# Two graph layers on one core: the queues of all engines rewritten for the pick stage, counts of block 0 in one run, eight slots of sign sums, weights split by VectorE

## The chip, the cores and the metric

The kernel runs on one core of a Trainium2 chip. The metric is the device time of one execution in microseconds (us). The engines work from queues of their own, each in the order in which its program is written, and wait for one another on semaphores. The text calls them by the profile's names: PE (TensorE), ACT (ScalarE), DVE (VectorE), POOL (GpSimd) and SP (SyncE, which here only issues DMA transfers).

## What is computed

`x` is 4096 x 256, `adj` a symmetric 4096 x 4096 matrix of 0 and 1 (some nodes have hundreds of neighbours, some a handful).

```python
def _L0_gnn_ref(x, real_edge_mask, fake_edge_mask, W1, b1, W2, b2):
    _, idx = jax.lax.top_k(fake_edge_mask.astype(jnp.float32), 16)   # the first 16 neighbours of a row
    res = jnp.sum(x[idx], axis=1) / 16
    h = jax.nn.relu((x + res) @ W1 + b1)
    return h @ W2 + b2

def _L1_gnn_ref(neuron_states, adjacency, Wq, Wk, Wv):
    q, k, v = (neuron_states @ w.T for w in (Wq, Wk, Wv))
    scores = jnp.where(adjacency.T, q @ k.T, -1e30)
    attn = jnp.where(adjacency.T, jax.nn.softmax(scores, axis=1), 0.0)
    return attn @ v

h = jnp.maximum(_layernorm(x), 0.0)
x = x + _L0_gnn_ref(h, adj, adj, W1, b1, W2, b2)
h = jnp.maximum(_layernorm(x), 0.0)
return x + _L1_gnn_ref(h, adj, Wq, Wk, Wv)
```

`top_k` over 0 and 1 takes the ones of a row from the left, and where a row has fewer than 16, the first columns that are zero.

## The kernel before

The 4096 nodes are eight blocks of 512. Layer 0 is done block by block, b = 0 to 7 (the pick stage), and layer 1, the attention, behind it over all blocks. The change touches the pick stage alone.

**Picking.** `picked` holds the adjacency of a block with the neighbours on partitions and the 512 nodes of the block in the free dimension: 32 tiles of 128 x 512 bytes, in eight chunks c of four tiles (`load_cols`, two blocks deep). `pick(b, c)` on DVE ANDs a chunk with a mask `near`, which is all ones where the neighbour lies within a node's reach, that is, before its 16th neighbour. `near` has two slots, so the mask of chunk c+2 waits for the pick of chunk c. `sum_picks(b, c)` on PE then adds the picked rows of h, as 16 matmuls of a high and a low half, into the PSUM tile `agg`.

**The reach.** For block 0 it comes from counts: `count_tile` on PE counts the neighbours so far with triangular matmuls into two alternating PSUM banks (`far`), and `near_first(c)` on ACT reads four such tiles and makes the mask. For the later blocks it comes from the rows of the adjacency, four row tiles k = 4(b-1) to 4(b-1)+3 for block b: `scan(k, 0..2)` on DVE makes running counts of a row tile (two scans of 1024 and two small operations, which give `pad` too), `sum_signs(k)` on ACT turns them into one sum of signs for each node in a slot of `spread` (four slots before), `turn_pads(b)` on PE transposes the pads into `far`, `pad_rows(b)` on DVE puts them into `picked`, `turn_reach(b)` on PE spreads the sums over `far`, and from then on `near_rows(b, c)` on ACT can make the masks of block b. While PE works on block b, these prepare block b+1. `turn_pads(b+1)` must wait for the last mask of block b, since that reads `far`, and `turn_reach(b+1)` for `pad_rows(b+1)`.

**The layer.** After the eight chunks of block b `add_self(b)` closes `agg`. `hid_high(b)` on ACT and `hid_low(b)` on DVE split it into two halves, and the next block's first `sum_picks` waits for `hid_low(b)`, since it overwrites `agg`. Within block b+1 stand the rest of block b's steps: `up_all`, `relu` (ACT, with a subtraction on POOL, L372), `down`, `add_residual`, `std_h`, `scale_h`, `relu_h`, `turn_h2`, `h_high`, `h_low`, `project_q`, `project_v`, `q_high`, `q_low`, `v_high`, `v_low`. POOL adds a bias to the next residual (L369).

**The order.** Nothing schedules: each engine's queue is written out by hand, so an instruction that waits holds up everything behind it on its engine. The rows of a later block are loaded by SP into a ring of three (`load_rows(k)` waits until row k-3 is counted), the weights by ACT's queue. In block 0 the layer norm `ln0` (statistics and scale on DVE, two blocks at a time, Relu and a cast to a high half on ACT) and `split_h` (DVE) make h. In block 7 ACT issues four mask loads (L887) ahead of `hid_high(7)`, each behind the landing of the one before.

In a steady block (b = 2 to 6) the loop of ACT ends like this, with the one of DVE beside it in the same manner:

```python
                h_high(b - 1)
                load_xres(b)
                if more:
                    near_rows(b + 1, 2)
                sum_signs(4 * b + 5)
                ...
                hid_high(b)
```

## Time and profile before

| what | value |
|---|---|
| median of 3 runs | 1259.11 us (1257.58 to 1262.02) |
| the profiled execution | 1259.55 us, of which the profile's span is 1257.8 us |
| PE busy | 1119.2 us (89%), 6933 matmuls |
| DVE busy | 876.7 us (70%) |
| ACT busy | 688.9 us (55%) |
| POOL busy | 353.4 us (28%) |
| mean granted clock of PE | 0.948 of full speed |

Busy shares are averages over a pick stage and an attention stage with different limits, so they say little by themselves. A granted clock of 1.0 is 2.4 GHz, and a stretch at the lower of the two levels, 1.2 GHz, pulls the mean of a longer stretch down. The tables below give times from the start of the span.

### The profile page before, as it was taken

To read this page: it belongs to the slowest core of one execution; us is meant where nothing else is said; L and a number is where in the kernel's file an instruction comes from. 1 tells how busy PE (TensorE), PEld (TensorE's weight loads), DVE (VectorE), ACT (ScalarE), POOL (GpSimd) and SP (SyncE) were. 2 spreads that over 40 slices of the span, in tenths; PEclk is the share of its full clock that TensorE was granted. 3 is DMA by queue.
4 is the path that set the end of the run, shared out by engine and by line. 5 is a ranking of instruction groups with operands and counts; after the bars stand their busy time and mean duration, and the time that the engine had idled before them with its cause. 6 is when DMAs were issued, how large, how long until landed. Compare 5 with 4: busy or idle time off the path is not lost.

```text
span 1257.8 us, 19702 instructions
## 1 busy us (share of the span) xinstructions
PE 1119.2 (89%) x6933; PEld 677.2 (54%) x6933; DVE 876.7 (70%) x976; ACT 688.9 (55%) x724; POOL 353.4 (28%) x188
## 2 busy tenths in 40 slices
PE   5577848787878798999899999999999999999988
PEld 1233524343434354545466666666666666666677
DVE  5646675656564642168988888988988988889870
ACT  5766465555555565154554655555546645655464
POOL 0002100111101012010443453444434434444455
PEclk8788979898889898999999999999999999999989
DMA  9212231313131300212100020110201200201010
GB/s 339 91 34 84 84 134 51 134 51 135 51 123 62 101 29 23 92 54 72 43 25 26 26 75 25 57 43 25 75 17 30 79 17 25 77 23 58 8 34 17
DMA packets 66649, 80.13 MB, mean 64 GB/s; under 512 B 4016, under 2 KB 50480, under 8 KB 66608
## 3 DMA queue, kind: packets, MB, share of 16 engines
q1 hardware_dynamic: 25200, 48.90, 11.7%
q10 hardware_dynamic: 41408, 30.68, 7.6%
q8 instruction: 26, 0.43, 0.1%
q14 instruction: 15, 0.12, 0.0%
HBM read 66.98 MB, written 12.58 MB: 63 GB/s over the span
## 4 chain that ended last, share of the span: by engine, by line
issue 69%; POOL 20%; PE 6%; ACT 3%; POOLq 1%; DVE 1%; ACTq 0%; DMA 0%; DVEq 0%
POOL region L384 16%; POOL region L372 2%; POOL region L369 2%; ACT v_lo L777 1%; PE ps L1299 1%; PE ps L1301 1%; PE ps L1300 1%; ACT region L795 1%; PE ps L1129 1%; PE ps L1074 1%; PE ps L1079 1%; PE ps L1077 0%; ACT region L782 0%; ACTq L900 0%; DMA region<-in_adj_cols 0%
## 5 line engine op out<-in xcount | busy, mean ns | idle before, releaser
L384 POOL TENSOR_TENSOR region<-region 128x1024 f16<-128x1024 f32 x128 | 291.7, 2280 | 405.7 <-ACT region L1034 405.6
L1129 PE MATMUL ps<-region 128*128 128x512 fp8e4 x1024 | 251.0, 406 | 63.7 <-DVE region L540 62.6
L1033 ACT ACTIVATE region<-region 128x1024 f16 (+1 forms) x128 | 135.2, 1056 | 292.1 <-DVE region L685 281.3
L1299 PE MATMUL ps<-v_hi,region 128*128 (+1 forms) x1024 | 281.0, 274 | 4.1 <-ACT region L1046 3.5
L1301 PE MATMUL ps<-v_hi,region 128*128 (+1 forms) x1024 | 280.6, 274 | 0.0
L1300 PE MATMUL ps<-v_lo,region 128*128 (+1 forms) x1024 | 279.9, 273 | 0.0
L1284 PE MATMUL ps<-region,kT_hi 128*128 (+1 forms) x1024 | 265.7, 381 | 8.9 <-DVE region L540 4.7
L1129 PEld LDWEIGHTS ps<-region 128*128 128x128 f16 x1024 | 104.9, 104 | 200.3 <-issue 97.5
L650 DVE SCALAR_TENSOR_TENSOR region<-region,ps 128x512 f32 (+2 forms) x256 | 168.5, 682 | 52.7 <-PE ps L1284 49.2
L663 DVE TENSOR_TENSOR region<-region 128x1024 f32<-128x1024 f32 x112 | 184.9, 1651 | 18.7 <-DVE region L650 13.3
L685 DVE TENSOR_TENSOR region<-region,ps 128x1024 f32 (+1 forms) x128 | 153.6, 1212 | 12.5 <-PE ps L1313 12.5
L1284 PEld LDWEIGHTS ps<-region,kT_hi 128*128 (+1 forms) x1024 | 99.9, 98 | 113.2 <-issue 12.7
L440 DVE TENSOR_TENSOR region<-region 128x512 uint32<-128x512 uint32 x64 | 44.0, 690 | 167.3 <-ACT region L808 143.8
L1284 PE MATMUL ps<-region,kT_lo 128*128 (+1 forms) x512 | 152.7, 379 | 0.0
L1034 ACT ACTIVATE region<-region 128x1024 f32 (+1 forms) x128 | 133.3, 1041 | 0.0
L897 ACT ACTIVATE region<-region 128x2048 uint8<-128x2048 uint8 x64 | 121.0, 1895 | 4.5 <-DVE region L650 3.4
L1299 PEld LDWEIGHTS ps<-v_hi,region 128*128 128x128 f16 x1024 | 100.3, 98 | 29.9 <-ACT region L1046 3.6
L1300 PEld LDWEIGHTS ps<-v_lo,region 128*128 128x128 f16 x1024 | 100.5, 98 | 23.7 <-issue 0.3
L369 POOL TENSOR_TENSOR region<-region 128x1024 f32<-128x1024 f32 x8 | 24.1, 3015 | 311.8 <-DMA region<-in_x 208.5
L1301 PEld LDWEIGHTS ps<-v_hi,region 128*128 128x128 f16 x1024 | 100.2, 98 | 13.5
L818 ACT ACTIVATE region<-region 128x2048 bf16<-128x2048 bf16 x28 | 53.5, 1911 | 90.8 <-DVE region L422 53.5
L372 POOL TENSOR_TENSOR region<-region 128x512 f16<-128x512 f32 x32 | 34.9, 1089 | 174.5 <-ACT region L830 174.5
(119 smaller groups left out, 1056.5 us busy)
## 6 DMA issues: line engine op xcount, KB each, us to landing
region<-in_adj_cols SPq DMA_DIRECT2D x64, 256.0 KB, 5.2
region<-in_adj ACTq DMA_DIRECT2D x64, 256.0 KB, 2.7
region<-in_adj SPq DMA_DIRECT2D x28, 512.0 KB, 3.4
x_scratch<-region ACTq DMA_DIRECT2D x8, 512.0 KB, 2.6
q_scratch<-region ACTq DMA_DIRECT2D x8, 512.0 KB, 2.8
region<-q_scratch SPq DMA_DIRECT2D x8, 512.0 KB, 4.3
region<-x_scratch SPq DMA_DIRECT2D x8, 512.0 KB, 3.5
out<-region SPq DMA_DIRECT2D x8, 512.0 KB, 3.1
```

Of the source, the lines that this page charges most:

```text
L384: nc.gpsimd.tensor_tensor(p_lo[:, slot], p_f[:, slot % 2], p_hi[:, slot], ALU.subtract).then_inc(p_ready, 1)
L650: nc.vector.scalar_tensor_tensor(ring_tile[:, n % RING * 2 + u, :], no_edge[:, jb % NMASK, 2 * (r % 2) + u], NEG, sc[:, bank, :], ALU.mult ...
L663: nc.vector.tensor_tensor(run_max, run_max, ring[:, n % RING], ALU.max).then_inc(maxed, 1)
L685: nc.vector.tensor_tensor(place, place, mc.unsqueeze(1).to_broadcast([P, 2, BLK]), ALU.subtract).then_inc(shifted, 1)
L897: nc.scalar.activation(slot, slot, ACT.Copy, scale=-1.0, bias=1.0).then_inc(flipped, 1)
L1033: nc.scalar.activation(p_hi[:, slot], place, ACT.Exp)
L1034: nc.scalar.activation(p_f[:, slot % 2], place, ACT.Exp).then_inc(exp_done, 1)
L1129: nc.tensor.matmul(agg[:, d, :], half[:, c * E + e, d * P:(d + 1) * P], picked8[:, b % 2, c * E + e, :], start=(first and e == 0 and half ...
L1284: last = nc.tensor.matmul(sc[:, bank, :], kT[s][:, d, bass.ts(tile, P)], q_in[:, i % 2, w, d, :], start=(n == 0), stop=(n == 5))
L1299: nc.tensor.matmul(acc[:, e, 0:D + 1], hi, v_hi[:, tile, 0:D + 1], start=first, stop=False)
L1300: nc.tensor.matmul(acc[:, e, 0:D], hi, v_lo[:, tile, :], start=False, stop=False)
L1301: last = nc.tensor.matmul(acc[:, e, 0:D + 1], lo, v_hi[:, tile, 0:D + 1], start=False, stop=final)
```

## The change

The same work is queued in another order on PE, ACT, DVE and SP. Four things go with it. In block 0 PE counts all eight chunks in one run ahead of the first `sum_picks`, and ACT reads them nearly without its layer norm in between. `spread` has eight slots in place of four, so that `sum_signs` of the next block need not wait until the four before are used. The high halves of the five weights are made by DVE (`tensor_copy`, a new instruction there) and no longer by ACT (`w_high`). And the scans of a row can be split around other work. SP's row loads are grouped to match (rows 7 to 10 behind the first block, then 11 to 15, 16 to 20, and so on; before, 7 to 12, then four at a time). Blocks 1, 2 and 3 have an order of their own, 4 to 7 share a loop. The diff, cut to its core:

```diff
-        spread = carve([E], F16, 2)
+        spread = carve([2 * E], F16, 2)
...
-                for k in range(7 if b == 1 else 4 * b + 5, min(4 * b + 9, (NB - 1) * E)):
+                for k in range(*{1: (7, 11), 2: (11, 16), 3: (16, 21)}.get(b, (4 * b + 5, min(4 * b + 9, (NB - 1) * E)))):
...
             def w_low(n):
+                dve.wait_ge(w_loaded[n], 16)
+                nc.vector.tensor_copy(w_split[n][0], w_f[n]).then_inc(w_hi, 1)
                 dve.wait_ge(w_hi, n + 1)
                 nc.vector.tensor_tensor(w_split[n][1], w_f[n], w_split[n][0], ALU.subtract).then_inc(w_lo, 1)
...
+            scan_all(8)
+            pick(2, 4)
+            pick(2, 5)
+            scan_all(9)
+            pick(2, 6)
+            pick(2, 7)
+            scan_all(10)
+            scan(11, 0)
+            scan(11, 1)
+            add_residual(1)
+            scan(11, 2)
+            pad_rows(3)
...
                 hid_low(b - 1)
                 q_low(b - 2)
                 v_low(b - 2)
+                pick(b, 3)
+                scan_all(4 * b + 2)
                 pick(b, 4)
-                scan_all(4 * b + 2)
                 pick(b, 5)
+                scan_all(4 * b + 3)
                 pick(b, 6)
-                scan_all(4 * b + 3)
+                scan(4 * b + 4, 0)
                 pick(b, 7)
-                scan_all(4 * b + 4)
-                add_residual(b - 1)
+                scan(4 * b + 4, 1)
+                scan(4 * b + 4, 2)
                 if more:
                     pad_rows(b + 1)
+                scan(4 * b + 5, 0)
+                add_residual(b - 1)
                 scale_h(b - 1)
...
                 if k < (NB - 1) * E:
                     act.wait_ge(counted, k + 1)
-                    if k >= E:
-                        act.wait_ge(reach_turned, k // E)
+                    if k >= 2 * E:
+                        act.wait_ge(reach_turned, k // E - 1)
...
             pe.wait_ge(masks_ready, 3)
-            for c in range(3):
+            for c in range(NB):
                 count_chunk(c)
-            for n in range(5):
+            count_total()
+            for n in range(NB):
                 sum_picks(0, FIRST[n])
-                count_chunk(n + 3)
-            count_total()
...
                 sum_picks(b, 2)
                 sum_picks(b, 3)
+                if more and b >= 4:
+                    turn_pads(b + 1)
                 if b == 1:
                     pe.wait_ge(w_lo, 4)
                 down(b - 1)
                 if b == 1:
                     weight_product()
-                if more and b > 1:
+                if b == 3:
                     turn_pads(b + 1)
+                if more and b >= 4:
+                    turn_reach(b + 1)
                 sum_picks(b, 4)
-                if more and b > 1:
+                if b == 2:
+                    turn_pads(b + 1)
+                if b == 3:
                     turn_reach(b + 1)
```

ACT's queue at the end of block 4, before. L851 is `h_high(3)`, L856 the load of a residual, L806 and L808 are a `near_rows`, L818 is `sum_signs(21)`, L823 `hid_high(4)`, L862 and L866 are `q_high(3)` and `v_high(3)`:

```order
L851 CAST kT_hi<-ps 128x2x512 [waits h2T_done]
L856 DMA region<-in_x 128x4x256 [waits x1_stored,h2_ready]
L806 ACTIVATE region<-ps,region 128x1024 [waits picks_ready,reach_turned]
L808 ACTIVATE region<-ps,region 128x1024
L818 ACTIVATE region<-region 128x2048 [waits reach_turned,counted]
L823 ACTIVATE region<-ps 128x1024 [waits agg_done]
L862 CAST region<-ps 128x1024 [waits q_stored,q_done]
L866 CAST v_hi<-ps 128x4x256 [waits v_done]
L806 ACTIVATE region<-ps,region 128x1024 [waits picks_ready,reach_turned]
L808 ACTIVATE region<-ps,region 128x1024
```

The same place in the changed kernel. L876 is `sum_signs(21)`, L914 the load, L909 `h_high(3)`, L864 and L866 a `near_rows`, L881 `hid_high(4)`, L920 and L924 `q_high(3)` and `v_high(3)`:

```order
L876 ACTIVATE region<-region 128x2048 [waits reach_turned,counted]
L914 DMA region<-in_x 128x4x256 [waits x1_stored,h2_ready]
L909 CAST kT_hi<-ps 128x2x512 [waits h2T_done]
L864 ACTIVATE region<-ps,region 128x1024 [waits picks_ready,reach_turned]
L866 ACTIVATE region<-ps,region 128x1024
L881 ACTIVATE region<-ps 128x1024 [waits agg_done]
L864 ACTIVATE region<-ps,region 128x1024 [waits picks_ready,reach_turned]
L866 ACTIVATE region<-ps,region 128x1024
L920 CAST region<-ps 128x1024 [waits q_stored,q_done]
L924 CAST v_hi<-ps 128x4x256 [waits v_done]
```

The last sum of signs of a block went from the place right ahead of `hid_high` to one ahead of `h_high`, and the mask of chunk 3 from behind `v_high` to behind `hid_high`.

DVE's queue at the same end of block 4, before. L557 is `h_low(3)`, L407 to L422 are the scan of row 21, L440 are picks (`cols_loaded1_2` names block 5's chunk 2), L540 is `hid_low(4)`, L562 `q_low(3)`:

```order
L557 TENSOR_TENSOR kT_lo<-ps,kT_hi 128x2x512 [waits h2T_hi]
L407 SCALAR_TENSOR_TENSOR region<-region 128x1024 [waits summed,rows_loaded0]
L411 SCALAR_TENSOR_TENSOR region<-region 128x1024 [waits dve_order]
L420 TENSOR_TENSOR region<-region 128x16 [waits dve_order,pads_turned]
L422 TENSOR_TENSOR region<-region 128x16 [waits dve_order]
L440 TENSOR_TENSOR region<-region 128x512 [waits cols_loaded1_2,near_ready]
L440 TENSOR_TENSOR region<-region 128x512 [waits cols_loaded1_3,near_ready]
L540 SCALAR_TENSOR_TENSOR region<-ps,region 128x1024 [waits hid_hi]
L562 TENSOR_TENSOR region<-ps,region 128x1024 [waits q_hi]
```

The same place in the changed kernel, where L413 to L424 are the rest of the scan of row 21, L441 picks, L562 `h_low(3)`, L545 `hid_low(4)` and L567 and L571 `q_low(3)` and `v_low(3)`:

```order
L413 SCALAR_TENSOR_TENSOR region<-region 128x1024 [waits dve_order]
L422 TENSOR_TENSOR region<-region 128x16 [waits dve_order,pads_turned]
L424 TENSOR_TENSOR region<-region 128x16 [waits dve_order]
L441 TENSOR_TENSOR region<-region 128x512 [waits cols_loaded1_0,near_ready]
L441 TENSOR_TENSOR region<-region 128x512 [waits cols_loaded1_1,near_ready]
L562 TENSOR_TENSOR kT_lo<-ps,kT_hi 128x2x512 [waits h2T_hi]
L441 TENSOR_TENSOR region<-region 128x512 [waits cols_loaded1_2,near_ready]
L545 SCALAR_TENSOR_TENSOR region<-ps,region 128x1024 [waits hid_hi]
L567 TENSOR_TENSOR region<-ps,region 128x1024 [waits q_hi]
L571 TENSOR_TENSOR v_lo<-ps,v_hi 128x1024 [waits v_hi_s]
L441 TENSOR_TENSOR region<-region 128x512 [waits cols_loaded1_3,near_ready]
```

The whole scan now stands ahead of the picks and of `h_low`, and the pick of chunk 3 behind `v_low`.

PE's queue in the middle of block 4, before: L1129 is a `sum_picks`, L1169 `down(3)`, L1099 `turn_pads(5)`, L1107 and L1111 are `turn_reach(5)`:

```order
L1169 MATMUL ps<-region 128x256 [waits act_lo]
L1169 MATMUL ps<-region 128x256 x47
L1099 MATMUL ps<-ident,region 16x128 [waits padded,near_ready,counted]
L1099 MATMUL ps<-ident,region 16x128 x3
L1129 MATMUL ps<-region 128x512 [waits picks_ready]
L1129 MATMUL ps<-region 128x512 x15
L1107 MATMUL ps<-ident,step 128x512 [waits padded,summed]
L1111 MATMUL ps<-ident,region 128x128 x8
```

The same place in the changed kernel, with L1176 for `turn_pads(5)`, L1246 for `down(3)`, L1184 and L1188 for `turn_reach(5)`, L1206 for a `sum_picks`:

```order
L1176 MATMUL ps<-ident,region 16x128 [waits padded,near_ready,counted]
L1176 MATMUL ps<-ident,region 16x128 x3
L1246 MATMUL ps<-region 128x256 [waits act_lo]
L1246 MATMUL ps<-region 128x256 x47
L1184 MATMUL ps<-ident,step 128x512 [waits padded,summed]
L1188 MATMUL ps<-ident,region 128x128 x8
L1206 MATMUL ps<-region 128x512 [waits picks_ready]
L1206 MATMUL ps<-region 128x512 x15
```

What lies between `turn_pads` and `turn_reach` was `sum_picks(4, 4)`, of 16 matmuls, and is now `down(3)`, of 48.

## Rows read from the trace of the kernel before

**Rows 1.** Busy time by stage: start and end, length, busy us of engines, PEclk, DMA.

```profile
0.00:104.17 104.17, 64.27 (x251) 24.86 (x252) 53.88 (x104) 66.15 (x97) 2.71 (x20) 0.82 0.48 160
104.17:175.05 70.88, 50.98 (x286) 27.31 (x287) 51.33 (x56) 43.06 (x52) 11.66 (x6) 0.86 0.21 69
175.05:429.04 253.99, 201.24 (x1093) 106.02 (x1093) 142.21 (x165) 140.33 (x164) 29.57 (x20) 0.90 0.28 95
302.01:365.97 63.96, 50.85 (x273) 26.65 (x274) 35.53 (x42) 35.14 (x41) 7.37 (x5) 0.90 0.26 90
429.04:483.70 54.66, 49.27 (x274) 26.03 (x274) 24.00 (x34) 31.57 (x37) 6.70 (x5) 0.94 0.08 30
483.70:536.43 52.73, 48.00 (x261) 25.39 (x261) 11.10 (x21) 19.01 (x25) 6.70 (x5) 0.95 0.22 70
536.43:1257.80 721.37, 705.47 (x4772) 467.58 (x4772) 594.17 (x601) 388.79 (x352) 296.09 (x132) 0.99 0.13 40
```

**Rows 2.** Timeline of PE in block 4: start, length, line, [idle before, releaser].

```profile
302.01 8.42 PE L1129 MATMUL ps<-region 128*128 128x512 fp8e4 x32 [8.48 <-DVE region L540]
310.27 5.38 PE L1150 MATMUL ps<-region 128*128 128x512 f16 x24
315.49 7.07 PE L1129 MATMUL ps<-region 128*128 128x512 fp8e4 x32
322.39 5.50 PE L1169 MATMUL ps<-region 128*128 128x256 f16 x48
...
336.40 0.59 PE L1107 MATMUL ps<-ident,step 128*128 128x512 f16 x1 [4.63 <-DVE region L458]
...
337.63 9.40 PE L1129 MATMUL ps<-region 128*128 128x512 fp8e4 x32
```

**Rows 3.** Timeline of all engines at the end of block 4.

```profile
351.54 3.01 POOL L369 TENSOR_TENSOR region<-region 128x1024 f32<-128x1024 f32 x1 [33.42 <-DMA region<-in_x]
...
352.44 4.25 DVE L411 TENSOR_TENSOR_SCAN region<-region 128x1024 bf16<-128x1024 uint8 x1
...
357.22 1.91 ACT L818 ACTIVATE region<-region 128x2048 bf16<-128x2048 bf16 x1 [6.25 <-DVE region L422]
...
359.13 1.00 ACT L823 ACTIVATE region<-ps 128x1024 f16<-128x1024 f32 x1
...
364.00 0.69 DVE L440 TENSOR_TENSOR region<-region 128x512 uint32<-128x512 uint32 x1 [6.21 <-ACT region L808]
364.61 1.22 DVE L540 SCALAR_TENSOR_TENSOR region<-ps,region 128x1024 f16<-128x1024 f32 x1
```

**Rows 4.** Groups of instructions in block 4: count, busy us, mean ns, idle before.

```profile
L411 DVE TENSOR_TENSOR_SCAN region<-region 128x1024 bf16<-128x1024 uint8 x4 | 11.3, 2826 | 0.1
L407 DVE TENSOR_TENSOR_SCAN region<-region 128x1024 bf16<-128x1024 uint8 x4 | 9.1, 2283 | 0.0
L808 ACT ACTIVATE region<-ps,region 128x1024 uint8<-128x1024 f32 x8 | 8.9, 1117 | 0.0
...
L818 ACT ACTIVATE region<-region 128x2048 bf16<-128x2048 bf16 x4 | 7.6, 1910 | 19.3 <-DVE region L422 10.1 <-PE ps L1111 9.2
L440 DVE TENSOR_TENSOR region<-region 128x512 uint32<-128x512 uint32 x8 | 5.5, 689 | 22.0 <-ACT region L808 22.0
```

**Rows 5.** Timeline of PE where blocks 1 and 2 begin.

```profile
104.17 8.35 PE L1129 MATMUL ps<-region 128*128 128x512 fp8e4 x32 [7.13 <-DVE region L540]
...
175.05 8.75 PE L1129 MATMUL ps<-region 128*128 128x512 fp8e4 x32 [16.16 <-DVE region L540]
```

**Rows 6.** Timeline of ACT in block 0: one layer norm, one reading of counts.

```profile
55.01 2.07 ACT L777 ACTIVATE v_lo<-kT_lo,region 128x256 f32<-128x256 f32 x4
...
66.25 1.27 ACT L795 ACTIVATE region<-ps,region 128x512 uint8<-128x512 f32 x2 [3.98 <-PE ps L1079]
```

**Rows 7.** Timeline of ACT at the end of block 7.

```profile
522.70 11.26 ACTq L887 DMA_DIRECT2D region<-in_adj  x4
534.00 1.02 ACT L823 ACTIVATE region<-ps 128x1024 f16<-128x1024 f32 x1 [10.85 <-DMA region<-in_adj]
```

More of the change, by code:

```diff
@@ L425, in scan_all @@
             def scan_all(k):
[L426 to L428 removed]
+                for n in range(3):
+                    scan(k, n)
             def pick(b, c):
```

263 lines of the change are left out of this document (158 added, 105 removed).

## Prediction

> **What bounds the kernel now.** I read the busy time by stage first. The attention stage runs from 536.43 us to the end of the span; PE is busy there for 705.47 of 721.37 us [rows 1], and the change does not touch it. The room is in the 536.43 us before: blocks 2 to 5 take 253.99 us, some 63.5 each, and PE is busy for 50.85 us of block 4's 63.96, DVE for 35.53, ACT for 35.14 [rows 1]. So no engine is full there; waits set the length. PE's timeline of block 4 names them. It waits 8.48 us for `hid_low` ahead of the first `sum_picks` and 4.63 us for `pad_rows` ahead of `turn_reach` [rows 2]: 50.85 + 8.48 + 4.63 = 63.96, the whole block. The waits cost twice. Two `sum_picks` take 6.90 us from start to start in the middle of the block (315.49 to 322.39), but 8.26 behind the first wait, and 9.40 against 7.07 behind the second [rows 2], and the mean granted clock of the block is 0.90 [rows 1]. Taking off those 1.4 and 2.3 us and about 0.6 on `turn_reach`, PE needs **46.5 us a block** when it does not pause.
>
> All engines at the end of block 4 show why `hid_low` is late. `hid_high` (L823) stands on ACT behind a sum of signs (L818) that waited 6.25 us for the scan of row 21, and `hid_low` (L540) on DVE behind the pick of chunk 3, which waited 6.21 us for its mask; that mask is made behind `v_high` [rows 3]. `agg` had been closed at about 352. Block 1 ends likewise with a wait of 16.16 us, block 0 with 7.13 [rows 5].
>
> **Block 4 in the new order.** Prices: a `sum_picks` 3.45, `up` 5.2, `down` 5.4 [rows 2]; a scan 2.28 + 2.35 + small ones = 5.1 (2.35 is the mean of the three undisturbed second halves), a mask two instructions of 1.1 that overlap a little, 2.0, a sum of signs 1.9, a pick 0.6 to 0.7 [rows 4]; halves 1.0 to 1.2 [rows 3]. I set 0 at the end of `add_self(b-1)`. `hid_high` follows at once, `hid_low` ends at 2.2, while PE projects until 5.3: the wait of 8.48 is covered. On ACT follow mask 3 (3.0), `q_high`, `v_high` (6.3), masks 4 (8.6) and 5 (10.6). Mask 6 waits for pick 4, which on DVE stands behind a scan: it ends at 15.8. Then a sum of signs (17.7), four `relu` at the pace of `up` (22.6) and mask 7 (24.6). PE has done two sums, `up` and two sums by 24.3, so `turn_pads(b+1)`, now ahead of `down`, waits 0.3. `pad_rows` follows at 28.5 on DVE, ahead of `down`'s end at 30.3, and `turn_reach` no longer waits. `add_residual` ends at 34, `relu_h` at 37, masks 0 and 1 of the next block by 41 and the last sum of signs by 43, all ahead of the end of `add_self` at 46.5, and `h_high` and `h_low` by 45.2. So blocks 5 and 6 take **46.8**. Block 4 gets its `hid_high` 2.9 late, behind `sum_signs(17)` and a mask, which makes mask 7 late by 1.6: **48.1**.
>
> **Blocks 1 to 3.** These have orders of their own, which I followed in the same way. Block 1 starts PE with two sums at the lower clock, 8.4 as now [rows 5]. The five new copies on DVE have no row; the nearest are the subtraction of the same size at 1.22 [rows 3] and, for a copy that would run faster, half of it. Even at 1.2 for the two large and 0.6 for the three small ones (4.2 in all) they end before pick 4 has its mask, so I take 0 and keep 4 for the range. PE closes `agg` 43.2 after its start, then waits 2 for the scan of row 7, which stands behind picks 6 and 7, and needs 6.4 more: **51.8**. In block 2 `relu` on ACT stands behind `sum_signs(8)`, which waits for a scan: `down` waits 3.9. `turn_pads(3)` needs the scan of row 11. DVE reaches its end 38.3 after the block's start (scan 8, two picks, scan 9, pick 6; pick 7 only at 24.8 behind its mask; scan 10, two thirds of scan 11, 3.3 of `add_residual`, the rest). PE is there at 32.2, so it waits 6.2; with 2.0 in small waits block 2 takes 46.5 + 12.1 = **58.6**. In block 3 PE waits 0.8 for row 15 and 2.3 for `pad_rows(4)`: **49.6**.
>
> **Block 7 and block 0.** In block 7 the scores wait for `hid_low(7)`, behind four mask loads of 11.26 us on ACT [rows 7] that the change does not move. From their start to the scores it is 536.43 - 522.70 = 13.7. PE reaches `turn_h2(6)` 34.7 after the block's start, the loads begin 1.6 later: 34.7 + 1.6 + 13.7 = **50.0**. In block 0 a read of counts is 0.64, a layer norm 2.07 and a cast of 1.0 [rows 6]. Chunks 0 and 1 are read by 14 as now, chunk 2 by 25, then ACT issues the weights until 32. The other five chunks, 20 tiles, go at 0.8 a tile (a read, and three matmuls of 0.22 from rows 2, in turn over two banks) or 1.3 at the lower clock, until 51. Behind them stand seven layer norms (21.7), four sums of signs (7.6) and a wait of about 4 for DVE's `ln0_b(4)`: 86. The last split, the last sums, the turns, a mask and the pick follow in DVE's queue, and block 1 begins at **95.8** against 104.17 [rows 5].
>
> **The sum.** Block 0: -8.4. Block 1: 51.8 for 70.88, -19.1. Blocks 2 to 5: 58.6 + 49.6 + 48.1 + 46.8 = 203.1 for 253.99, -50.9. Block 6: 46.7 for 54.66, -8.0. Block 7: 50.0 for 52.73, -2.7. Together -89.1. Two prices come on top. Behind the two long waits of block 2 PE falls to the lower clock again, which cost 1.4 and 2.3 each time above: +4. And a scan beside a POOL addition took 4.25 in place of 2.35 [rows 3]; in block 1 that scan, row 7, is on the path: +2. That leaves -83 against the profiled execution of 1259.55 (span 1257.8, median of the runs 1259.11): **1177 us**.
>
> The Trainium skill ("SBUF — State Buffer", section "SBUF: two separate sides") says that VectorE and GpSimd hold a shared port as an exclusive lock, so that the loser waits out the other's whole instruction. The rows bear it out: from the scan's start at 352.44 to the addition's end at 354.55 are 2.1 us, and the scan was 1.9 longer. By that rule the collision of row 7 could cost the whole 3.0 of an addition, and the sum would be 1178.
>
> **The rivals.** (1) *The chain of ACT and DVE keeps some wait in every block.* My block of 46.8 leaves `turn_pads` 0.3 late and little slack behind it. Block 6, which has two scans fewer, still takes 54.66 with PE at 49.27 [rows 1]; if blocks 3 to 6 stay at that, the sum is -8.4 - 19.1 - 4.4 - 9.3 - 9.3 - 8.4 - 0 - 2.7 = -62, **1198 us**. Against it: 35 us of work on DVE and on ACT fit into 47. (2) *Block 0 wins nothing*: the layer norms, which now start behind the counts, cost what the counts save, and block 2's wait is longer by the price of the copies: +8 and +4, **1189**. (3) *Slower.* `turn_pads(b+1)` ahead of `down` holds up PE where it did not before. It decides from 83/5 = 17 us more in each of blocks 2 to 6, which would need mask 7 at 41 instead of 24.6, for example because a row lands late and every scan, sum of signs and mask behind it slips; then **1262** or more. Against it: a row tile is asked for three scans ahead, and DMA is busy for 0.28 of blocks 2 to 5 [rows 1]. (4) *The waits only move*: `hid_high` stays late behind whatever ACT waits for, in all blocks, and block 0 pays its layer norms: **1258**. Against it: in the new order no sum of signs stands between `h_high` and `hid_high` from block 4 on. (5) Block 2's waits stay away, since the masks come earlier than I have them: **1165**.
>
> **Chances.** The forecast, within some 12 us of 1177, 0.66; (1) 0.16, (2) 0.08, (5) 0.05, (3) 0.03, (4) 0.02. The range from **1160** to **1199** takes in the forecast, (1), (2) and (5). A time within 0.3%, 1255.3 to 1262.9, is about what a measurement of this kernel can tell from no change: faster 0.95, same 0.02, slower 0.03.
>
> **What would show it.** Right: the wait of `sum_picks` for `hid_low` is gone from block 3 on, blocks 5 and 6 are 47 long at a granted clock near 1.0, block 2 is the longest behind block 1 and shows `turn_pads(3)` waiting for the scan of row 11, scores begin at about 453, and the attention stage keeps its 721. Wrong: blocks of 54 with PE waiting for a mask or for `relu`; block 1 beginning later than 104; a scan that waits for its row.

## The result, and the profile after

| | before | changed |
|---|---|---|
| median of the runs | 1260.13 us (1257.58 to 1262.02) | **1172.75 us** (1169.69 to 1176.93) |
| profiled execution, span | 1259.55, 1257.8 us | 1169.69, 1167.9 us |
| mean granted clock of PE | 0.948 | 0.983 |

The ratio is 0.931, with a 95% interval of 0.9272 to 0.9348. The forecast was 1177 us, with a range of 1160 to 1199.

The busy time by stage of the changed kernel answers to [rows 1]: start and end, length, busy us of PE, PEld, DVE, ACT and POOL, PEclk, DMA. The stretches are blocks 1, 2, 4 and 6 and the attention.

```profile
92.33:147.18 54.85, 50.63 (x286) 27.24 (x286) 46.03 (x50) 32.42 (x39) 11.20 (x6) 0.95 0.26 90
147.18:205.48 58.30, 51.22 (x274) 27.00 (x275) 42.16 (x48) 42.90 (x50) 7.05 (x5) 0.91 0.32 107
257.79:306.86 49.07, 46.41 (x276) 25.51 (x274) 36.88 (x42) 36.35 (x43) 9.04 (x5) 1.00 0.34 119
354.58:401.95 47.37, 46.34 (x276) 25.55 (x274) 26.63 (x34) 31.18 (x37) 7.09 (x5) 1.00 0.17 60
450.57:1167.90 717.33, 700.67 (x4772) 467.44 (x4772) 589.77 (x601) 388.44 (x352) 299.33 (x132) 1.00 0.13 40
```

Block 4 took 63.96 us with PE busy for 50.85 at a clock of 0.90; it now takes 49.07 with PE busy for 46.41 at 1.00. The work is the same: the 4.4 us that PE is busy for less are those at the lower clock. DVE and ACT do as much as before (36.88 and 36.35 against 35.53 and 35.14), in less time. So the gain of block 4 is waits taken out, and the clock that they cost.

PE's timeline shows which waits are left and which are gone. The first rows are the waits of blocks 1 to 3, with two rows beside them, and the last five are block 4 up to the first sums of block 5, the place of [rows 2]. L1206 is a `sum_picks`, L1176 `turn_pads`, L1184 the first matmul of `turn_reach`, L1246 `down`, L1266 `project_q`.

```profile
92.33 9.69 PE L1206 MATMUL ps<-region 128*128 128x512 fp8e4 x32 [4.22 <-DVE region L545]
...
140.49 0.39 PE L1176 MATMUL ps<-ident,region 128*16 128x128 f16 x4 [3.71 <-DVE region L424]
140.82 0.60 PE L1266 MATMUL ps<-kT_hi,region 128*128 128x512 f16 x2
...
170.48 8.22 PE L1246 MATMUL ps<-region 128*128 128x256 f16 x48 [3.71 <-POOL region L372]
...
185.31 0.39 PE L1176 MATMUL ps<-ident,region 128*16 128x128 f16 x4 [3.15 <-DVE region L424]
185.63 5.31 PE L1206 MATMUL ps<-region 128*128 128x512 fp8e4 x16
...
231.45 0.39 PE L1176 MATMUL ps<-ident,region 128*16 128x128 f16 x4 [1.13 <-DVE region L424]
...
237.64 0.59 PE L1184 MATMUL ps<-ident,step 128*128 128x512 f16 x1 [2.24 <-DVE region L459]
...
257.79 7.07 PE L1206 MATMUL ps<-region 128*128 128x512 fp8e4 x32
...
279.36 0.38 PE L1176 MATMUL ps<-ident,region 128*16 128x128 f16 x4 [2.38 <-issue]
280.02 5.51 PE L1246 MATMUL ps<-region 128*128 128x256 f16 x48 [0.28 <-POOL region L372]
285.37 0.38 PE L1184 MATMUL ps<-ident,step 128*128 128x512 f16 x1
...
306.86 7.07 PE L1206 MATMUL ps<-region 128*128 128x512 fp8e4 x32
```

The first two sums of a block took 8.42 behind a wait of 8.48 [rows 2]; they take 7.07 in blocks 4 and 5 and wait for nothing. `turn_reach` follows `down` at once where it waited 4.63. The wait of 16.16 where block 2 began [rows 5] is gone too, and block 1 now ends with 3.71 for the scan of row 7. The wait of 2.38 that the view calls "issue" ends when mask 7 is done on ACT (279.25).

All engines of the changed kernel, in two places. The first is the end of block 1: the scan of row 7 (L413, L422) beside POOL's addition (L369). The second is the end of block 4, the place of [rows 3].

```profile
135.72 2.34 DVE L413 TENSOR_TENSOR_SCAN region<-region 128x1024 bf16<-128x1024 uint8 x1
...
136.62 3.57 POOL L369 TENSOR_TENSOR region<-region 128x1024 f32<-128x1024 f32 x1 [26.57 <-DMA region<-in_x]
138.16 2.06 DVE L422 TENSOR_TENSOR region<-region 128x16 f32<-128x16 bf16 x1
...
296.22 1.91 ACT L876 ACTIVATE region<-region 128x2048 bf16<-128x2048 bf16 x1
...
301.81 1.02 ACT L881 ACTIVATE region<-ps 128x1024 f16<-128x1024 f32 x1 [0.67 <-PE ps L1216]
...
302.87 1.23 DVE L545 SCALAR_TENSOR_TENSOR region<-ps,region 128x1024 f16<-128x1024 f32 x1 [1.00 <-ACT region L881]
...
309.24 0.68 DVE L441 TENSOR_TENSOR region<-region 128x512 uint32<-128x512 uint32 x1
```

The last sum of signs (L876) is done 3.7 us before `agg` is closed, so `hid_high` (L881) waits for PE alone, `hid_low` (L545) follows it, and the pick of chunk 3 (309.24) comes 6 us behind.

### The profile page after: what moved, and what is told of

It reads as the page before. It is cut to its first block, busy times and chain, and to the rows that moved or that the text cites. A ratio compares the mean times of both kernels' runs of the same rounds, so it can differ in the third digit from the quotient of the medians.

```text
span 1167.9 us, 19698 instructions
## 1 busy us (share of the span) xinstructions
PE 1096.9 (94%) x6933; PEld 672.1 (58%) x6933; DVE 881.9 (76%) x981; ACT 684.5 (59%) x719; POOL 359.5 (31%) x188
## 4 chain that ended last, share of the span: by engine, by line
issue 66%; POOL 22%; PE 6%; ACT 2%; DVE 2%; POOLq 1%; ACTq 0%; DMA 0%; DVEq 0%
POOL region L384 17%; POOL region L372 3%; POOL region L369 2%; PE ps L1380 1%; PE ps L1382 1%; PE ps L1381 1%; PE ps L1151 1%; ACT v_lo L835 1%; ACT region L853 1%; PE ps L1206 1%; PE ps L1156 1%; PE ps L1154 1%; DVE region L473 0%; DVE region L413 0%; DVE region L466 0%
## 5 line engine op out<-in xcount | busy, mean ns | idle before, releaser
L384 POOL TENSOR_TENSOR region<-region 128x1024 f16<-128x1024 f32 x128 | 295.0, 2305 | 399.4 <-ACT region L1111 399.3
L1365 PE MATMUL ps<-region,kT_hi 128*128 (+1 forms) x1024 | 262.9, 379 | 7.7 <-DVE region L707 4.0
L1206 PE MATMUL ps<-region 128*128 128x512 fp8e4 x1024 | 232.8, 385 | 12.2 <-DVE region L466 7.3
L720 DVE TENSOR_TENSOR region<-region 128x1024 f32<-128x1024 f32 x112 | 179.3, 1601 | 20.2 <-DVE region L707 14.8
L1206 PEld LDWEIGHTS ps<-region 128*128 128x128 f16 x1024 | 100.4, 99 | 134.2 <-issue 11.6
L1111 ACT ACTIVATE region<-region 128x1024 f32 (+1 forms) x128 | 133.3, 1041 | 0.0
L441 DVE TENSOR_TENSOR region<-region 128x512 uint32<-128x512 uint32 x64 | 50.5, 797 | 70.4 <-ACT region L866 59.7
L369 POOL TENSOR_TENSOR region<-region 128x1024 f32<-128x1024 f32 x8 | 20.4, 2548 | 239.0 <-DMA region<-in_x 145.3
L372 POOL TENSOR_TENSOR region<-region 128x512 f16<-128x512 f32 x32 | 41.4, 1304 | 157.7 <-ACT region L888 157.3
L1365 PEld LDWEIGHTS ps<-region,kT_lo 128*128 (+1 forms) x512 | 50.1, 98 | 60.4
```

What stands on the lines that cost most here:

```text
L384: nc.gpsimd.tensor_tensor(p_lo[:, slot], p_f[:, slot % 2], p_hi[:, slot], ALU.subtract).then_inc(p_ready, 1)
L720: nc.vector.tensor_tensor(run_max, run_max, ring[:, n % RING], ALU.max).then_inc(maxed, 1)
L1111: nc.scalar.activation(p_f[:, slot % 2], place, ACT.Exp).then_inc(exp_done, 1)
L1206: nc.tensor.matmul(agg[:, d, :], half[:, c * E + e, d * P:(d + 1) * P], picked8[:, b % 2, c * E + e, :], start=(first and e == 0 and half ...
L1365: last = nc.tensor.matmul(sc[:, bank, :], kT[s][:, d, bass.ts(tile, P)], q_in[:, i % 2, w, d, :], start=(n == 0), stop=(n == 5))
```

## The experiments

Lengths of blocks 1 to 7 and the beginnings of block 1 and of the attention, in us, each from one profiled execution; medians and ratios (with 95% intervals, against the kernel before on the same chip) from the runs.

| kernel | block 1 at | 1 | 2 | 3 | 4 | 5 | 6 | 7 | attention at | median | ratio |
|---|---|---|---|---|---|---|---|---|---|---|---|
| before | 104.17 | 70.88 | 62.96 | 64.00 | 63.96 | 63.07 | 54.66 | 52.73 | 536.43 | 1260.13 | 1 |
| changed | 92.33 | 54.85 | 58.30 | 52.31 | 49.07 | 47.72 | 47.37 | 48.62 | 450.57 | 1172.75 | 0.9310 [0.9272, 0.9348] |
| four slots | 91.56 | 57.27 | 59.23 | 52.38 | 49.06 | 47.72 | 47.38 | 48.28 | 452.88 | 1175.80 | 0.9331 [0.9311, 0.9350] |
| tail undone | 92.48 | 56.03 | 59.40 | 52.34 | 55.80 | 54.44 | 53.02 | 51.03 | 474.54 | 1194.79 | 0.9482 [0.9456, 0.9508] |
| block 0 undone | 101.48 | 56.05 | 59.40 | 52.11 | 50.29 | 47.72 | 47.37 | 48.83 | 463.25 | 1185.30 | 0.9407 [0.9388, 0.9425] |
| weights on ACT | 90.78 | 57.08 | 58.29 | 52.09 | 49.07 | 47.72 | 47.37 | 48.19 | 450.59 | 1173.62 | 0.9324 [0.9296, 0.9352] |
| before + eight slots | 105.33 | 70.96 | 62.87 | 64.11 | 64.04 | 62.97 | 54.72 | 52.07 | 537.07 | 1256.57 | 0.9980 [0.9967, 0.9993] |
| before + tail | 105.53 | 71.07 | 54.45 | 53.42 | 52.69 | 53.27 | 46.75 | 48.23 | 485.41 | 1206.35 | 0.9584 [0.9569, 0.9599] |
| + pads | 103.45 | 71.06 | 50.79 | 49.21 | 49.21 | 49.21 | 46.27 | 48.21 | 467.41 | 1191.04 | 0.9456 [0.9435, 0.9477] |
| + end of block 1 | 104.81 | 55.04 | 67.09 | 49.21 | 49.22 | 49.22 | 46.27 | 48.10 | 468.96 | 1191.20 | 0.9447 [0.9425, 0.9469] |
| + relu first | 105.44 | 55.19 | 61.62 | 49.21 | 49.21 | 49.21 | 46.28 | 48.86 | 465.02 | 1186.11 | 0.9399 [0.9365, 0.9433] |
| late residual | 92.55 | 54.45 | 56.99 | 52.11 | 50.69 | 47.72 | 47.37 | 47.84 | 449.72 | 1172.39 | 0.9296 [0.9274, 0.9319] |
| four waits out | 90.98 | 51.48 | 55.23 | 52.27 | 49.06 | 47.72 | 47.38 | 47.63 | 441.75 | 1162.38 | 0.9228 [0.9216, 0.9241] |
| two more waits | 90.65 | 51.47 | 55.91 | 55.27 | 47.72 | 47.72 | 47.38 | 48.19 | 444.31 | 1164.99 | 0.9244 [0.9220, 0.9268] |

### Eight slots of the sums of signs: taken away, and alone

```diff
-        spread = carve([2 * E], F16, 2)
+        spread = carve([E], F16, 2)
...
-                    if k >= 2 * E:
-                        act.wait_ge(reach_turned, k // E - 1)
+                    if k >= E:
+                        act.wait_ge(reach_turned, k // E)
```

> The changed kernel with four slots of sign sums again (a sum of signs of the next block waits for turn_reach before it), all else as changed. Theory, that the order of the queues makes the gain: in the changed order turn_reach stands right behind down, at 286.03 us in block 4, and sum_signs(20), which ran at 283.30, would start at 286.1 and end at 288.0; ACT waits for the statistics until 289.51 anyway, so nothing comes later. Same time, within 1 us; blocks 5 and 6 stay at 47.4 to 47.7. Rival, that the eight slots make the gain, since ACT before waited 9.2 us a block for turn_reach at this place: some 3 to 5 us in each of blocks 3 to 6, 12 to 20 us slower.

The second run is the kernel before with the same edit the other way round.

> The kernel before with eight slots of sign sums and nothing else changed. Theory, that the order makes the gain: the sum of signs that waited 9.2 us for turn_reach runs early, and with it the standard deviation, which then waits for its statistics alone, 4 us earlier; but the masks of the next block still wait for turn_reach and hid_low for the sum of signs at the end. Same time within 0.3%, blocks of 63 to 64 us. Rival, that the slots matter: 4 us in each of blocks 2 to 5, 16 us faster.

Blocks 3 to 6 are the same within 0.15 us in both pairs, and neither median moves by more than 0.3%. So the slots carry little or nothing in either order. ACT did wait 9.2 us of a block for `turn_reach` in the kernel before [rows 4], but nothing that PE waits for hung on that. Blocks 1 and 2 of the first run are 2.4 and 0.9 longer, but not by the slots (block 2 is 59.40 in tail undone, which has all eight). For block 1, PE behind the same wait of 3.71 shows why (timeline of PE, four slots):

```profile
139.66 0.59 PE L1176 MATMUL ps<-ident,region 128*16 128x128 f16 x4 [3.71 <-DVE region L424]
140.18 1.03 PE L1266 MATMUL ps<-kT_hi,region 128*128 128x512 f16 x2
```

Two matmuls of `project_q` took 0.60 in the changed kernel's profile and take 1.03 here: in one execution PE was at 2.4 GHz behind this wait, in the other at 1.2.

### The tail order: undone, and alone

"Tail" is the order at the end of a block: the last scan and its sum of signs ahead of `h_high` and `h_low`, mask 3 behind `hid_high` and pick 3 behind `v_low`. Undone in blocks 4 to 7 of the changed kernel (ACT's sum of signs; mask 3 and DVE's part likewise):

```diff
-                if b >= 4:
-                    sum_signs(4 * b + 5)
...
                 h_high(b - 1)
...
                 if more:
                     near_rows(b + 1, 2)
+                if b >= 4:
+                    sum_signs(4 * b + 5)
```

> The changed kernel with the end of a block in the old order, in blocks 4 to 7 alone: the scan of row 4b+5 behind h_low, its sum of signs right ahead of hid_high, mask and pick of chunk 3 as before. Theory, that the wait for hid_low at the block's end was most of what a steady block lost: PE waits about 8.5 us for hid_low ahead of blocks 5 and 6 and 5 ahead of block 7, and the lower clock behind each wait costs 1.4 more: 26 us slower, about 1199. Rival, that the wait only stands where something else would wait (masks, relu, POOL): blocks of 50 to 51, 10 us slower.

Alone, in blocks 2 to 7 of the kernel before (ACT's part):

```diff
+                sum_signs(4 * b + 5)
+                load_xres(b)
                 h_high(b - 1)
-                load_xres(b)
                 if more:
                     near_rows(b + 1, 2)
-                sum_signs(4 * b + 5)
...
                 hid_high(b)
+                if more:
+                    near_rows(b + 1, 3)
                 q_high(b - 1)
                 v_high(b - 1)
-                if more:
-                    near_rows(b + 1, 3)
```

> The kernel before with the end of a block alone in the new order, in blocks 2 to 7: scan and sum of signs of row 4b+5 ahead of h_low and h_high, mask of chunk 3 behind hid_high, its pick behind v_low. Theory, that this place holds most of the gain of the steady blocks: the waits of 8.5 us for hid_low ahead of blocks 3 to 6 and of 5 ahead of block 7 go, and 1.4 us at the lower clock with each: blocks 2 to 5 at 54 and block 6 at 49, 45 us faster, 1215. Rival, that the wait moves on to pad_rows, relu or a mask: half of it, 1238.

Undone, blocks 4 to 7 are 55.80, 54.44, 53.02 and 51.03, and the whole is 22 us longer (26 were expected); PE waits for `hid_low` again, 6.57 us ahead of block 5 where 8.5 were expected (timeline of PE, tail undone):

```profile
316.05 8.49 PE L1208 MATMUL ps<-region 128*128 128x512 fp8e4 x32 [6.57 <-DVE region L545]
```

Alone, it makes the kernel before 53 us faster (45 were expected), 60% of what the whole change gives (4.16% of 6.90%), and blocks 3 to 5 come to some 53. What is left in them is the other wait of [rows 2], unchanged (timeline of PE, before + tail):

```profile
264.07 0.58 PE L1108 MATMUL ps<-ident,step 128*128 128x512 f16 x1 [4.62 <-DVE region L458]
...
265.30 8.86 PE L1130 MATMUL ps<-region 128*128 128x512 fp8e4 x32
```

### The kernel before, piece by piece

Three edits follow on top of the tail. First, `pad_rows(b+1)` ahead of `add_residual(b-1)` on DVE, two lines exchanged.

> The kernel before with two places in the new order: the end of blocks 2 to 7, which alone gave 1206.35 us, and pad_rows(b+1) ahead of add_residual(b-1) on DVE in blocks 2 to 6. Theory (what is left of a steady block's gain is turn_reach waiting for pad_rows behind the residual): the wait of 4.62 us of turn_reach falls to about 1.2 in blocks 2 to 5, and the sum behind it is no longer at the lower clock, so each of these blocks is 3.4 to 5 us shorter, blocks 4 and 5 come to about 48, and the whole to about 1188 (1185 to 1193). Rival (the residual, now behind the pads, makes relu_h and the turn late and gives it back): the wait goes and another of PE takes its place; 1 us a block or less, 1201 to 1206.

The wait falls to 1.30, and the two sums behind it run at the full clock, 7.07 in place of 8.86 (timeline of PE, + pads):

```profile
255.00 0.38 PE L1108 MATMUL ps<-ident,step 128*128 128x512 f16 x1 [1.30 <-DVE region L458]
...
255.66 7.07 PE L1130 MATMUL ps<-region 128*128 128x512 fp8e4 x32
...
269.25 0.60 PE L1190 MATMUL ps<-kT_hi,region 128*128 128x512 f16 x2 [1.30 <-DVE kT_lo L557]
```

Each of blocks 2 to 5 is 3.5 to 4.2 shorter. Against the rival, only 1.30 came back, as a wait for `h_low`. Then the end of block 1 (DVE's part; on ACT `hid_high(1)` follows the sum of signs 7 at once):

```diff
+                    hid_low(1)
                     pick(2, 0)
-                    scan_all(8)
+                    q_low(0)
+                    v_low(0)
                     pick(2, 1)
-                    scan_all(9)
+                    scan_all(8)
                     pick(2, 2)
+                    scan_all(9)
```

> The kernel before with three places in the new order: the two of the run above, and the end of block 1, where hid_high(1) follows the sum of signs 7 at once and hid_low(1) follows pad_rows(2), ahead of the masks and picks of block 2 and of scans 8 and 9. Block 0, the four slots, the weights on ACT and the order of PE stay as before. Theory (the time lies in the places where a half of the hidden layer, or the pads, stand behind waiting work): the wait of 16.16 us at the start of block 2 goes, block 1 is 55 to 57 in place of 71, block 2 some 4 longer since two scans more fall into it, and the whole is 1174 to 1180, that is, the rewrite's time of 1172.75 and its 12 us of block 0. Rival (the rest of the rewrite, PE's and SP's order, carries a part of it): blocks 1 and 2 together win 6 or less, 1183 to 1190.

The theory missed. The rival came nearer, since blocks 1 and 2 together won nothing, but it put the cause on PE's and SP's order. Block 1 gave its 16 us and block 2 took all of them back: 55.04 + 67.09 = 122.13 against 71.06 + 50.79 = 121.85. All engines of that run show where:

```profile
178.59 1.91 ACT L822 ACTIVATE region<-region 128x2048 bf16<-128x2048 bf16 x1 [3.83 <-DVE region L422]
...
184.49 0.70 ACT L833 ACTIVATE region<-ps,region 128x512 f32<-128x512 f32 x1
...
185.84 4.00 POOL L372 TENSOR_TENSOR region<-region 128x512 f16<-128x512 f32 x2 [35.56 <-ACT region L834]
...
192.53 1.25 PE L1173 MATMUL ps<-region 128*128 128x256 f16 x5 [8.02 <-POOL region L372]
```

The four `relu` (from 184.49) stand on ACT behind masks 4 and 5 and the sum of signs 9, which waits for its scan. Before, the longer wait at the block's start would have hidden that one. The last edit takes the `relu` ahead of these:

```diff
                     near_rows(2, 3)
-                    sum_signs(9)
                     continue
...
-                near_rows(b, 4)
-                near_rows(b, 5)
+                if b > 2:
+                    near_rows(b, 4)
+                    near_rows(b, 5)
                 for c in range(HC):
                     relu(b - 1, c)
+                if b == 2:
+                    near_rows(2, 4)
+                    near_rows(2, 5)
+                    near_rows(2, 6)
+                    sum_signs(9)
                 sum_signs(4 * b + 2)
-                near_rows(b, 6)
+                if b > 2:
+                    near_rows(b, 6)
```

> The run with three places (1191.2 us; block 1 55.04, block 2 67.09) with one more change on ACT alone, in block 2: the four relu of block 1 stand first, ahead of the masks of chunks 4 and 5 and of the sum of signs 9, which follows mask 6. In that run down(1) waited 8.02 us, since the four relu stood behind that sum and those masks and began at 184.49, 12 us after up(1) had ended. Theory (ACT's order in block 2 is the bound behind the three places): down starts at about 182 to 184 in place of 192.5, and turn_pads(3), which then waits for scan 11, some 5 to 8 earlier; block 2 is 60 to 62 and the whole 1183 to 1186, and what is then left to the rewrite besides block 0's 12 us is what it won in the first two blocks by moving scans. Rival (DVE's scans are the bound there, since blocks 1 and 2 together hold the same nine scans and their masks): the wait moves from down to turn_pads in full, block 2 stays at 66 to 67, the whole at 1190 to 1192.

`down` starts at 184.93 and waits for nothing, and 5.5 of the 16 us are won; the rest waits for a pick and, for 5.96, for the scan of row 11 (timeline of PE, + relu first):

```profile
181.46 3.63 PE L1139 MATMUL ps<-region 128*128 128x512 fp8e4 x16 [3.53 <-DVE region L440]
184.93 5.50 PE L1179 MATMUL ps<-region 128*128 128x256 f16 x48
...
196.38 0.59 PE L1109 MATMUL ps<-ident,region 128*16 128x128 f16 x4 [5.96 <-DVE region L422]
```

### Block 0 undone

The changed kernel with PE's, ACT's and DVE's order of block 0 as before (PE's part shown).

```diff
-            for c in range(NB):
+            for c in range(3):
                 count_chunk(c)
-            count_total()
-            for n in range(NB):
+            for n in range(5):
                 sum_picks(0, FIRST[n])
+                count_chunk(n + 3)
+            count_total()
+            sum_picks(0, FIRST[5])
...
```

> The changed kernel with block 0 in the old order on PE, DVE and ACT (counts between the first sums), the weights still split by DVE. Theory, that the counts in one run save what block 0 lost waiting for layer norms: block 1 begins at about 103 instead of 92.3, and the whole is 11 us slower, 1184. Rival, that part of the 11.8 us is from ACT no longer casting two weights there (2.0 us) and from hid_high standing ahead of the first mask: block 1 begins at 99 to 101, 7 to 9 us slower.

Block 1 begins 9.2 later, at 101.48, between theory and rival, and the median is 12.6 longer. The order of block 0, with the counts in one run, is thus worth some 9 us by itself. The kernels with the old block 0 begin block 1 at 103.45 to 105.53, so another 2 to 4 lie in what this run leaves as changed, which was not taken apart. What the median shows beyond 9.2 stands in blocks 1, 2 and 4, each some 1.2 longer, which is within the scatter that the clock gives these blocks: blocks 1 and 2 of tail undone, which has the changed block 0, are 56.03 and 59.40 as well.

### Weights split by ACT again

```diff
             def w_low(n):
-                dve.wait_ge(w_loaded[n], 16)
-                nc.vector.tensor_copy(w_split[n][0], w_f[n]).then_inc(w_hi, 1)
                 dve.wait_ge(w_hi, n + 1)
...
```

ACT makes the high halves again, two behind the last sum of signs of block 0 and three behind the `relu` of block 1.

> The changed kernel with the high halves of the weights cast by ACT again, two behind the last sum of signs of block 0, three behind the relu of block 1. Theory, that the move of the casts is worth little: ACT idles 3.0 us ahead of hid_high(0), so the first two are covered; the other three (1.6 us) push masks 4 and 5 and then the scan of row 5 and all behind it, so block 1 is about 1.6 us longer, the whole the same within 0.3%. Rival, that the casts on DVE cost, since they stand ahead of the picks there and beside POOL: 2 to 4 us faster with ACT.

1173.62 against 1172.75: no difference that the runs can tell. In the changed kernel a copy of 128 x 1024 on DVE takes 0.68 us, where the subtraction of the same size takes 1.23 (timeline of DVE):

```profile
94.79 0.68 DVE L582 CAST region<-region 128x1024 f16<-128x1024 f32 x1
95.50 1.23 DVE L584 TENSOR_TENSOR region<-region 128x1024 f16<-128x1024 f32 x1
```

### The collision with POOL, and the waits that are left

In the changed kernel POOL's addition made the small operation L422 behind scan 7 2.06 us long instead of 0.18. The next run puts the residual's load on ACT behind `hid_high(1)` in place of ahead of `h_high(0)`, so that the addition comes later.

> The changed kernel with the load of the second residual (and with it POOL's addition) behind hid_high(1), away from the scan of row 7. Theory, that POOL's addition holds up DVE there: the small operation behind the scan, 2.06 us now, takes 0.18, turn_pads(2) comes 1.9 us earlier and block 1 is 1.5 to 2 us shorter; the addition meets the picks of block 2 instead, which have time. Rival, that something else makes that operation slow: block 1 stays at 54.9.

All engines of that run:

```profile
138.35 0.18 DVE L422 TENSOR_TENSOR region<-region 128x16 f32<-128x16 bf16 x1
...
138.79 0.39 PE L1176 MATMUL ps<-ident,region 128*16 128x128 f16 x4 [1.81 <-DVE region L424]
...
144.04 2.35 POOL L369 TENSOR_TENSOR region<-region 128x1024 f32<-128x1024 f32 x1 [33.87 <-DMA region<-in_x]
...
144.73 2.21 DVE L441 TENSOR_TENSOR region<-region 128x512 uint32<-128x512 uint32 x1 [1.72 <-ACT region L866]
...
147.00 5.35 PE L1206 MATMUL ps<-region 128*128 128x512 fp8e4 x24 [1.81 <-DVE region L441]
```

The wait of `turn_pads` falls from 3.71 to 1.81, as the price of 1.9 says, but the addition now meets the first pick of block 2, 2.21 in place of 0.69, and the sum waits 1.81 for that. Block 1 is 0.4 shorter, where 1.5 to 2 were expected, and the median is the same: the collision moved.

The next run takes out four waits by order: `ln0_b(4)` earlier in block 0, `turn_pads(2)` behind `project_q`, the `relu` of block 2 ahead of `sum_signs(8)`, the end of scan 11 and `pad_rows(3)` ahead of the residual. It also keeps the late load of the run above and puts `sum_signs(11)` ahead of the standard deviation. PE's part:

```diff
                 if b == 1:
-                    turn_pads(b + 1)
-                if b == 1:
                     pe.wait_ge(w_lo, 5)
...
                 if b == 1:
+                    turn_pads(b + 1)
                     turn_reach(b + 1)
```

> The changed kernel with four waits seen in its trace taken out by order alone: in block 0 ln0_b(4) ahead of the second scan of row 2 (ACT waited 4.06 us for it); in block 1 the residual's load late and project_q ahead of turn_pads(2); in block 2 relu ahead of sum_signs(8), scan 11 and pad_rows(3) ahead of add_residual(1), and sum_signs(11) ahead of the standard deviation. Theory, that each block is a chain that can be read from the rows: block 0 shorter by 3, block 1 by 2 to 3, block 2 by 6 to 7: 11 to 13 us faster than the changed kernel, about 1161. Rival, that other waits take their place at once, as behind relu in block 2, where the masks come later for it: 3 to 5 us.

1162.38 us, 10.4 less than the changed kernel, the fastest version here. Block 1 gave 3.4, block 0 1.4; block 2 gave 3.1 where 6 to 7 were expected, since `turn_pads(3)` then waits longer for the scan (timeline of PE):

```profile
176.53 0.59 PE L1175 MATMUL ps<-ident,region 128*16 128x128 f16 x4 [5.69 <-DVE region L424]
```

The last run moves `turn_pads(3)` and `turn_reach(3)` one sum later each and, in block 3, `pad_rows(4)` ahead of the residual.

> The changed kernel with the four waits taken out (1162.38 us) and three steps more: in block 2 PE turns the pads behind the sixth and spreads the reach behind the seventh sum of picks, one sum later each; in block 3 DVE writes the pads ahead of the residual. Theory (PE waits 5.69 us for scan 11 in block 2 and 2.2 for the pads in block 3, and later places hide it): block 2 is 2 to 3.5 us shorter, block 3 is 2 to 3 shorter, the whole is 1156 to 1159. Rival (behind these waits stands a chain of ACT and DVE that is as long, so that the masks, or h_low and hid_high of block 3, come late by as much): the waits change their place in PE's timeline, the blocks stay at 55.2 and 52.3 within 0.7, the whole at 1161 to 1163.

The theory missed, and the waits changed their place as the rival says: 5.69 became 2.22 for the scan, 2.83 at `turn_h2` (L1255) for `relu_h`, and 2.05 at `project_q` (L1265) for `h_low`, and in block 3 the 2.24 of `turn_reach(4)` became 5.08 for `h_low(2)`. The rival's size holds for block 2 alone: block 3 came out 3.0 longer, where 0.7 was its bound, block 4 1.3 shorter, and the median, 1164.99, lies above its 1161 to 1163. The timeline of PE in that run:

```profile
176.16 0.39 PE L1175 MATMUL ps<-ident,region 128*16 128x128 f16 x4 [2.22 <-DVE region L424]
183.60 1.09 PE L1255 MATMUL ps<-ident,region 128*128 128x128 f32 x8 [2.83 <-ACT region L903]
191.09 0.61 PE L1265 MATMUL ps<-kT_hi,region 128*128 128x512 f16 x2 [2.05 <-DVE kT_lo L562]
...
245.82 1.03 PE L1265 MATMUL ps<-kT_hi,region 128*128 128x512 f16 x2 [5.08 <-DVE kT_lo L562]
```

Blocks 2 and 3 are bound by the chain of scans, masks and halves on DVE and ACT, not by the place where PE meets it.

## Why the prediction came out as it did

The terms of its sum against the two profiled executions, in us:

| term | forecast | measured |
|---|---|---|
| block 0 | -8.4 | -11.8 |
| block 1, with the collision | -17.1 | -16.0 |
| blocks 2 to 5, with the clock's +4 | -46.9 | -46.6 |
| block 6 | -8.0 | -7.3 |
| block 7 | -2.7 | -4.1 |
| attention | 0 | -4.0 |
| together | -83.1 | -89.9 |

**The mechanism of the steady blocks is shown.** PE needs 46.5 us a block when it does not pause, and it was busy for 46.41 and 46.34. The tail's place on ACT and DVE made `hid_low` late: moved alone it gives 53 us, undone it costs 22. The 4.63 for `pad_rows` was the second wait: moved on top of the tail it gives 15 to 16. Blocks 4 to 6 came out 0.7 to 1.0 above their 48.1, 46.8 and 46.7, mostly by `turn_pads` waiting 2.38 for mask 7 in block 4 (forecast 1.9) and 1.03 in the next two (forecast 0.3), and by 0.28 that `down` waits for POOL in blocks 4 and 5.

**Block 2 was right in its chain, and wrong in what was added to it.** The scan of row 11 was forecast to end 38.3 after the block's start; `turn_pads(3)` started 38.1 after it. The `relu` stood behind the sum of signs 8, and `down` waited 3.71 (forecast 3.9). But the forecast added 2.0 for small waits, which came to 0.2, and 4 for the lower clock. `down` did run at the lower clock, 8.22 against 5.51, but ahead of a wait that takes up what it loses: `turn_pads(3)` waited 3.15 in place of 6.2. The profile of four slots shows the exchange: there `down` is 1.1 shorter, the wait 1.1 longer, and `turn_pads(3)` starts 38.1 after the block's start again (timeline of PE, four slots):

```profile
172.13 7.14 PE L1246 MATMUL ps<-region 128*128 128x256 f16 x48 [3.71 <-POOL region L372]
...
186.97 0.59 PE L1176 MATMUL ps<-ident,region 128*16 128x128 f16 x4 [4.25 <-DVE region L424]
```

Time lost ahead of a wait is not paid twice. What the clock cost was the 1.7 behind `turn_pads(3)`, where a sum took 5.31 in place of 3.62. So block 2 came out at 58.3, not 62.6.

**Block 3 was forecast 2.7 too short: a third wait was left out.** Its first two are there (1.13 and 2.24, forecast 0.8 and 2.3). Behind the second, `turn_reach` and the two sums ran in part at the lower clock, which cost 1.7, and 0.30 of a wait for `h_low(2)` followed. The clock is not the cause, though. In the profile of late residual PE kept the full clock there and waited for `h_low(2)` instead, 1.74, and the block is as long, 52.11 against 52.31 (timeline of PE, late residual):

```profile
250.84 0.61 PE L1266 MATMUL ps<-kT_hi,region 128*128 128x512 f16 x2 [1.74 <-DVE kT_lo L562]
```

`h_low(2)` stands on DVE behind the scan of row 17 and a pick that met POOL's addition (timeline of DVE, changed kernel):

```profile
245.94 2.65 DVE L441 TENSOR_TENSOR region<-region 128x512 uint32<-128x512 uint32 x1 [2.50 <-ACT region L866]
```

The forecast had no term for this path. The miss of block 2 is cancelled by this one and by the microsecond that blocks 4 and 5 each ran over, so it is luck that the row of blocks 2 to 5 looks exact.

**Block 1** was met within 1.1 us. The parts that the forecast names add to 51.6, not 51.8. `agg` was closed 44.4 after the start (forecast 43.2), since the first two sums took 9.5 and not 8.4, and `turn_pads` waited 3.71 (forecast 4 with the collision). The collision of scan 7 with POOL was there, on the small operation behind the scan, and cost 2.06 - 0.18 = 1.9 (forecast 2). The Trainium skill ("SBUF — State Buffer", section "SBUF: two separate sides") says that VectorE and GpSimd hold their shared port as an exclusive lock. The trace agrees: the addition, begun while the scan ran, ends at 140.19, and L422, 0.18 of work, ends at 140.22. The forecast by that rule alone, 3.0, was a bound; part of the addition's 3.57 lies beside the scan, whose end at 138.06 is 2.1 ahead of its own.

**Block 0 was mis-sized**, by 3.4. Chunk 2 was read by 25 as forecast, but the last count at 48.8, not 51. ACT had issued the weights by 30.9, not 32, and read two of the twenty tiles, counted by then, in 1.26; from 36.75 on, with PE back at the full clock, it read two tiles in 1.6. This is ACT's timeline in block 0 (L853 is a reading of counts, L835 a layer norm, L876 a sum of signs), with the mask loads of block 7 (L945) as its last row:

```profile
47.50 1.33 ACT L853 ACTIVATE region<-ps,region 128x512 uint8<-128x512 f32 x2 [0.33 <-PE ps L1156]
...
64.39 2.07 ACT L835 ACTIVATE v_lo<-kT_lo,region 128x256 f32<-128x256 f32 x4 [4.06 <-DVE region L491]
...
81.17 1.89 ACT L876 ACTIVATE region<-region 128x2048 bf16<-128x2048 bf16 x1
...
437.80 10.30 ACTq L945 DMA_DIRECT2D region<-in_adj  x4
```

From the last count to the last sum of signs it is 34.2, with the forecast wait of 4 for `ln0_b(4)` measured at 4.06. The forecast has 35 there, of which the parts that it names make 33.3. From there to block 1 it is 9.3 (forecast 9.8, without a price for its parts).

**Block 7** won 1.4 more: the mask loads began 35.9 after its start (forecast 36.3) and took 10.30 in place of the 11.26 of [rows 7].

**Attention** was forecast unchanged. Its 717.3 lies in the 717.0 to 724.5 of all executions here, whose code is the same, so the 4.0 is mostly scatter; 1.7 of it is seen at its start, where 12 matmuls took 2.6 us behind a wait of 3.29 and took 4.3 behind 4.73 in the kernel before, at the lower clock.

**The rivals.** (1) would show blocks of 54 and a PE that waits for a mask or `relu`; only block 2 did, and PE's wait for mask 7 in blocks 4 to 6 is 1.0 to 2.4, in blocks of 47 to 49. (2) falls by both its parts: block 0 gains 11.8, and the copies cost nothing that the runs can tell. (3) and (4) fall by blocks 4 to 6. (5), block 2 without its waits, did not come; taking them out was worth 3 and stopped at the scans. The run with the end of block 1 alone shows what (4) would have looked like: a wait of 16 that only moves.

**Where the 87 us come from.** In ratios, so in per cent of the time before: tail 4.2, pads 1.3, end of block 1 with `relu` first 0.6, block 0 1.0 (undone). That is 7.0 of the 6.9 measured, so nothing of size is left for the eight slots, the weights or the rest of the reorder taken together. The ratios have intervals of 0.15 to 0.4 either side, so a term of some 6 us could hide in this sum. The rest of the reorder is not nothing in each block: against + relu first, which has all these pieces but block 0's, block 2 of the changed kernel is 3.3 shorter and block 5 1.5, block 3 is 3.1 longer and block 6 1.1. PE's new order, with `down` between `turn_pads` and `turn_reach`, was not tried by itself.

## What to carry to other kernels

In queues written by hand, look at the instruction for which the bound engine waits, and at what stands ahead of it in its own queue: an instruction that itself waits there (here a sum of signs for a scan, a pick for a mask) delays it for nothing, and moving it is worth the wait plus what the clock loses behind it. A wait taken out pays only as far as the chain behind it is shorter: block 1's 16 us were lost again in full in block 2 until `relu` was moved as well, and then 5.5 of them stayed. And time lost ahead of another wait (a slow `down`, a collision) is paid by that wait's slack first.
